# Multiplying a tile of zeros into the scores' bank of the local attentions

### What is the reference?

```python
def _layer(x, wqkv, qs, ksc, wo, lg, lb, w1, b1, w2, b2):
    h = shift_token(x)
    q, k, v = split(h @ wqkv, 3)            # 8 heads of 64
    q, k = rotary_xpos(l2norm(q) * qs, l2norm(k) * ksc)
    attn = softmax(mask(8 * q @ k.T))
    x = x + (attn @ v) @ wo
    h = layernorm(shift_token(x)) * lg + lb
    a, g = split(h @ w1 + b1, 2)            # 682 each
    return x + (a * gelu(g)) @ w2 + b2

x = x + self_attention(layernorm(x))
x = x + cross_attention(layernorm(x), ctx)
x = x + layer_1(layer_0(x))
```

### What does the change do?

In both local attentions PE now waits, ahead of a quad's transposes, for the quad's exponentials (`s_probs_ready`, which the last of the four exponentials raises), and then multiplies the tile of zeros by itself into the first 256 columns of the quad's bank, twice. Then it waits for the normalised probabilities as before. The bank's scores have been read by then, and the transposes write over the zeros. That is 2 matmuls for each of 2 quads, 2 samples and 2 layers.

```diff
 WARMING = 12
+KEEPING = 2
...
             def transpose_probs(m, phase, j):
+                if phase >= LOCAL0:
+                    pe.wait_ge(m.s_probs_ready, BEFORE[phase] + j + 1)
+                    for _ in range(KEEPING):
+                        pe.matmul(m.B[j][:, 0:2 * P], warm[:, 0:P], warm[:], start=True, stop=True)
                 pe.wait_ge(m.s_normed, BEFORE[phase] + j + 1)
                 for h in range(QUAD):
                     last = pe.transpose(m.B[j][:, h * P:(h + 1) * P], m.probs[j][:, h, :], ident[:])
```

### What does the profiler show before the change?

How to read it: one execution, slowest core, us unless ns; L and a number is a source line. 1 busy time by engine, 2 the same in 40 slices (tenths; PEclk the granted TensorE clock), 3 DMA queues, 4 the chain that set the end, 5 groups by cost and what they waited for, 6 DMA issues and landing times.

```text
span 164.1 us, 3210 instructions; the slowest of 8 cores (159.8 to 164.1 us)
## 1 busy us (share of the span) xinstructions
PE 135.0 (82%) x924; PEld 100.5 (61%) x924; DVE 91.5 (56%) x234; ACT 73.7 (45%) x281; POOL 61.4 (37%) x81
## 2 busy tenths in 40 slices
PE   6959988987558949859587599999898874999993
PEld 5847856765436834325265498858553652799992
DVE  2122459677696565899833416359659445217342
ACT  3011599502899002243758353235437466602240
POOL 6110066964097211564652312007408906006200
PEclk9995999999995599999999999999999998579999
DMA  3796945860009992000000000000000000000001
GB/s 69 186 315 189 302 130 118 318 253 2 0 16 302 274 358 95 0 0 4 0 0 0 0 4 2 0 0 4 0 2 0 0 4 0 0 0 2 4 0 64
DMA packets 6448, 12.39 MB, mean 75 GB/s; under 512 B 1740, under 2 KB 5024, under 8 KB 5920
## 3 DMA queue, kind: packets, MB, share of 16 engines
q1 hardware_dynamic: 6144, 12.12, 23.2%
q10 hardware_dynamic: 288, 0.07, 0.2%
HBM read 11.92 MB, written 0.26 MB: 74 GB/s over the span
## 4 chain that ended last, share of the span: by engine, by line
PE 50%; DVE 14%; ACT 12%; issue 9%; POOL 6%; DMA 4%; SPq 2%; DVEq 0%; ACTq 0%; POOLq 0%
PE bank L728 11%; ACT probs L981 10%; PE bank L676 6%; PE bank L737 5%; PE bank L640 5%; PE bank L557 4%; DMA C<-in_ctx 4%; PE bank L652 3%; PE bank L663 3%; POOL probs L1050 3%; PE bank L550 3%; DVE wide L874 3%; PE bank L632 2%; DVE ss L858 2%; DVE wide L872 2%
## 5 line engine op out<-in xcount | busy, mean ns | idle before, releaser
L1050 POOL TENSOR_TENSOR probs<-probs,rec 128x512 f32<-128x512 f32 x24 | 25.1, 1050 | 31.1 <-DVE rec L831 31.0
L728 PE MATMUL bank<-hT,w 128*128 128x128 f32 (+1 forms) x176 | 23.0, 283 | 0.0
L728 PEld LDWEIGHTS bank<-hT,w 128*128 128x128 f32 (+1 forms) x176 | 22.2, 196 | 1.0 <-issue 0.5
L1095 POOL TENSOR_TENSOR rn<-ss,minus_half 128x8 f32<-128x8 f32 x8 | 14.2, 1773 | 22.5 <-DVE ss L861 22.5
L820 DVE TENSOR_REDUCE negmax<-bank 128x4 f32<-128x512 f32 x24 | 15.9, 684 | 11.8 <-PE bank L632 6.9
L981 ACT ACTIVATE probs<-bank,negmax 128x128 f32<-128x128 f32 x64 | 22.4, 462 | 0.0
L557 PE MATMUL bank<-w_qkv,xL 128*128 128x512 f32 x48 | 21.7, 599 | 0.7 <-ACT xL L951 0.7
L640 PE MATMUL bank<-ident,probs 128*128 128x128 f32 x96 | 16.2, 300 | 5.8 <-POOL probs L1050 5.5
L981 ACT ACTIVATION_READ_ACCUMULATOR probs<-bank,negmax 128x1 f32 x64 | 18.8, 303 | 0.0
L640 PEld LDWEIGHTS bank<-ident,probs 128*128 128x128 f32 x96 | 11.6, 152 | 10.4 <-issue 10.0
L1023 ACT ACTIVATE gate<-bank,b 128x128 f32<-128x128 f32 (+1 forms) x24 | 8.6, 366 | 17.0 <-PE bank L728 16.7
(11 more groups left out here) (104 smaller groups left out, 225.2 us busy)
## 6 DMA issues: line engine op xcount, KB each, us to landing
w_qkv<-in_w_qkv SPq DMA_DIRECT2D x2, 1536.0 KB, 11.5
w<-in_w SPq DMA_DIRECT2D x2, 1386.0 KB, 12.0
w<-in_w SPq DMA_DIRECT2D x2, 640.0 KB
wo_loc<-in_wo_loc SPq DMA_DIRECT2D x2, 512.0 KB, 13.8
w_cross<-in_w_cross SPq DMA_DIRECT2D x1, 768.0 KB, 7.6
w_self<-in_w_self SPq DMA_DIRECT2D x1, 512.0 KB, 6.3
X<-in_x SPq DMA_DIRECT2D x2, 128.0 KB, 4.4
w_self<-in_w_self SPq DMA_DIRECT2D x1, 256.0 KB, 7.1
```

The costliest lines, as they stand in the source:

```text
L728: last = pe.matmul(bank[0:n, at:at + P], w_1[l][:, k, col:col + n], m.hT[:, k, :], start=k == 0, stop=k == KT - 1)
L1050: pool.tensor_tensor(m.probs[j][:], m.probs[j][:], m.rec[j][:].unsqueeze(2).broadcast_to([P, QUAD, P]), ALU.mult).then_inc(m.s_normed, 1)
L1095: pool.tensor_tensor(m.rn[:, which, :], m.ss[:, which, :], minus_half[:], ALU.pow).then_inc(m.s_rn_ready, 1)
```

### How fast was the old version?

| what | value |
|---|---|
| time, median of 3 runs | 165.38 us (164.39 to 170.46) |
| profiled execution | 165.69 us, span of its slowest core 164.1 us |
| spans of the cores | 159.8 to 164.1 us |
| PE busy | 135.0 us (82%), 924 matmul instructions |
| DVE, ACT, POOL busy | 91.5, 73.7, 61.4 us |
| shares of the chain that ended last | PE 50%, DVE 14%, ACT 12%, issue 9%, POOL 6% |
| wait of PE for `probs` before L640, whole span | 5.5 us, 9 times |

### What was predicted before the run?

The prediction took the bound as a chain alternating between PE, the scalar and vector engines and GpSimd, with PE not full. It summed 165.4 + 3.5 + 0.2 - 2.7 = 166.4 us, 8 times in 10 between 163.2 and 169.2.

### Faster or slower?

New time over old: 1.0076, so slower.

Over 20 runs of each kernel the ratio of after to before is 1.0076, 95% interval 1.0043 to 1.0108: about 1.3 us slower (0.0076 times 165.23 us; the interval is 0.7 to 1.8 us). The medians are 165.23 us before and 166.06 us after. In some executions the cores of one die show a lower clock and take longer; every ratio here leaves these executions out, and the medians do not. The change added about 3 us in one place of the chain and took almost as much out of another, and the time moved by less than one per cent.

What follows compares the result with a forecast made beforehand.

Steps and rivals of the forecast that it cites:

- A pair costs 0.87 us, and four of the eight pairs lie in the chain: Local attentions, first sample's transposes: its two pairs add 1.74 us in each layer, 3.5 us together.
- The second sample's pairs cost 0 to 0.3 us: Local attentions, second sample: its pairs fall into PE's waits while the chain runs through GpSimd, counted as 0 to 0.3 us.
- Clock worth 2.7 us comes back on the slowest core: After the second local attention: the clock's fall vanishes or halves on most cores, credited 2.7 us on the slowest core.
- The sum of 1.0 us more than before: Whole kernel: 165.4 + 3.5 + 0.2 - 2.7 = 166.4 us; chance 0.70 for within 2%.
- Faster by over 2%: Whole kernel: needs both clock falls gone on every core and part of the pairs hidden; chance 0.07.
- The way to the other side: Local attentions: pairs too late or too few, clock still falls, whole 3.5 us stays, 168.9 us or more; chance 0.23.

### Why was the prediction right, and what in it was too weak?

**The main cause.** The change puts a pair of zero matmuls on PE (TensorE) ahead of the transposes of each quad, which is a group of four heads, for both samples of a core and in both local layers. These are two halves that nearly cancel.

The first sample's zero matmuls stand in the chain of work that ends last, with the second sample's scores queued behind them, and cost 3.3 us. From the copy of the second sample's local queries to the first sample's attention outputs it took 4.46 us before and 6.03 us after in layer 0. From the query transposes to those outputs in layer 1 it took 4.15 and 5.88 us.

The second sample's matmuls run while the chain goes through GpSimd and cost nothing that the traces show. They keep PE's granted clock at 2.4 GHz after each local attention. From the last hidden transposes of the first sample to the end, the core that set the time took 24.35 us before and 21.71 us after in the traced executions, 2.64 us less.

3.30 less 2.64 is 0.66 us, just under the lower edge of the measured 1.3 us (0.7 to 1.8). Over all eight cores, the time from the copy of the second sample's local queries to the end rose from a mean of 83.4 us (81.3 to 84.9) to one of 84.3 us (83.6 to 85.5) in the two traced executions, which is 0.9 us. Part of that is a third, earlier fall of the clock near 80 us, about when the first zero matmul starts, which three cores had after and none before. It was also met in two runs without zero matmuls at that place. How much of the 1.3 us is due to it, and whether the first sample's matmuls make it more frequent, is open.

The halves taken apart show the same. With the second sample's matmuls alone the kernel took 161.8 us, ratio 0.978 (0.965 to 0.991). With the first sample's alone it took longer than before, ratio 1.036 (1.014 to 1.058). With all of them it is 1.0076.

**A pair costs 0.87 us, and four of the eight pairs lie in the chain, 3.5 us together: right.** A pair took 0.86 us, so four are 3.44 us, and the stretches grew by 3.30. The 0.14 us between them lie in layer 0: there the chain before had 0.59 us for the last four instructions of the transposes, and 0.44 us after.

**The second sample's pairs cost 0 to 0.3 us: right, at the low end.** From the first sample's attention outputs to its hidden transposes the chain took 7.07 us before and after in layer 0, and 7.07 and 7.08 us in layer 1. It runs through ScalarE, VectorE and GpSimd for most of that, and PE had idle time enough for the pairs.

**Clock worth 2.7 us comes back on the slowest core: right in size.** It was 2.64 us from the slowest core before to the slowest after, and 1.0 to 3.0 us core by core. The forecast had the falls vanish or halve on most cores. Both falls behind the attentions, near 90 and near 140 us, vanished on all eight cores.

Before, core 2 showed a granted clock of 1.2 GHz from about 138.7 to 145.5 us, after 2 us in which PE was busy for 1.09 us. In the first microsecond of that stretch the chain ran through GpSimd and VectorE, and in the other 5.75 us through PE. The groups of matmuls took less than twice as long at the lower clock (the second sample's product of the probabilities with the values 1.91 us for 1.03, two hidden transposes 0.66 us for 0.41), which fits that 5.75 us at half speed cost 2.64 us and not 2.9. The Trainium skill, TensorE: Matmul & The Clock Gate, section Terms, puts the penalty at about the throttled time times (1 - K/N), where K/N is the granted share of the clock. By that, an estimate from the page, 6.8 us at 0.50 would cost 3.4 us; the chain gave 2.64 us, and the measurement decides.

The Trainium skill says on the page TensorE: Matmul & The Clock Gate, in section Part 1: The HAM clock gate, that the clock is set "based on how busy the PE has been recently". The trace agrees: matmuls of zeros on zeros counted as work, and with the same added wait but no matmul the clock fell near 140 us on all eight cores.

**The sum of 1.0 us more than before: right, in part by luck.** The terms gave 3.5 and 0.2 less 2.7 us, and the chains gave 3.30 and 0.0 less 2.64, which is 0.66 us. The early fall near 80 us, worth 1.68 us on the cores that had it, was not in the sum. So the counted terms came out 0.34 us too high, a term was left out, and that the forecast lies so near the measured 1.3 us (0.8 us by the medians) is more than the steps earned.

**"Faster by over 2% would need both falls gone on every core and part of the pairs hidden": too weak a condition.** Both came true (no fall behind either attention on any core, half of the pairs hidden) and the kernel was slower. The sum itself had counted these gains already: the half that is not hidden costs 3.3 us and the fall at the end gives back 2.64. Nor does the fall near 90 us help every core. Before, the two cores that reached the local layers at about 81 us (2 and 7) had no such fall, showed a clock of 1.00 from 80 to 96 us, and took 82.9 and 82.8 us from there to the end. Core 0, at 79.1 us, had both falls, took 84.9 us, and ended level with core 2 at 164.0. After, the five cores without the early fall took 83.6 to 83.8 us. That is 1.3 us less than core 0 took before and 0.7 us more than core 2. What was needed besides is that no pair costs time: without the first sample's the ratio is 0.978, and even there the interval does not show over 2%.

**The way to the other side, that the clock falls all the same and the whole cost stays: it did not happen.** With the second sample's matmuls left out it did: the clock fell near 90 us on all eight cores and near 140 us on six. What kept this from coming true were the second sample's matmuls, which run in PE's waits ahead of the fall.

### What carries over to other kernels?

Work put on PE to hold its clock should run only where the chain goes through another engine just then. Judge each place by the chain of waits, one by one, and not the loop as a whole: here half of the places were free and gave all of the gain, and the other half cost more than the gain (3.3 us against 2.64). On several cores, read every core's windows for a fall of the clock, and credit it on the cores that would end last, since the falls differ from core to core in the same execution.

### What did the runs show of the hardware that was not expected?

- One zero matmul of 256 columns ahead of each of the second sample's quads, about 0.43 us of PE instead of 0.86, held the clock as well as two, on all eight cores of the traced execution.
- On core 2 before, PE's longest wait in the 8 us ahead of the fall at 138.7 us was 0.8 us (ahead of the output projection and of the transposes). The same core waited 1.1 us near 91 us and kept its clock. So the longest single wait does not tell whether the clock falls.
- Nor do rows of like busy time. With the first sample's zero matmuls alone, PE was busy 1.06 and 0.94 of 2 us from 138 and from 140 us on core 0, and 0.97 and 1.04 on core 2. Core 0 kept a clock of 1.00 and core 2 fell to 0.50.
- The kernel before, in one execution, had its last stretch, from the first sample's hidden transposes to the end, at 22.64 us on one core and 24.71 us on another. With the zero matmuls it was 21.66 to 21.75 us on all, once the clock stayed up.
